# Strassen's seven block products for the value projection of a pre-norm transformer layer

**Profiler page.** The page is one execution under the profiler, slowest core; times in us unless marked ns, Lnnn a source line. Parts: engine busy times, 40 slices in busy tenths (PEclk is TensorE's granted clock), DMA queues, the critical chain, the costliest instruction groups (busy, mean ns, idle before and its releaser), DMA issues.

```text
span 1098.6 us, 19245 instructions
## 1 busy us (share of the span) xinstructions
PE 1072.4 (98%) x6385; PEld 623.0 (57%) x6385; DVE 858.7 (78%) x1720; ACT 738.0 (67%) x1446; POOL 732.5 (67%) x747
## 2 busy tenths in 40 slices
PE   7999999999999999999999999999999999999898
PEld 7644646555564655556464555646465555646477
DVE  6978787887877787787777788777778878778873
ACT  5876757676676757666675767667576766766462
POOL 2158777676877767678776767787676768776210
PEclk9999999999999999999999999999999999999999
DMA  4554545544555554455554554637465554556302
GB/s 135 108 125 85 120 108 125 118 88 108 102 109 111 123 115 99 98 116 103 108 120 110 119 93 108 124 80 126 107 121 115 95 109 96 110 96 114 75 1 76
DMA packets 354626, 115.30 MB, mean 105 GB/s; under 512 B 305888, under 2 KB 348384, under 8 KB 354528
## 3 DMA queue, kind: packets, MB, share of 16 engines
q1 hardware_dynamic: 354528, 114.08, 50.2%
HBM read 36.44 MB, written 2.10 MB: 35 GB/s over the span
## 4 chain that ended last, share of the span: by engine, by line
PE 80%; POOL 10%; DVE 3%; ACT 2%; issue 2%; DMA 2%; SPq 1%; POOLq 0%; DVEq 0%; ACTq 0%
PE psC L1137 52%; PE psS L1137 15%; PE psC L1298 12%; POOL wqk L503 3%; POOL wqk L500 3%; DMA pT<-p 2%; POOL qkT L552 1%; POOL raw L539 1%; POOL raw L533 1%; POOL raw L541 1%; DVE qk L937 1%; POOL raw L531 1%; ACT qkT L723 1%; DVE res L1023 1%; DVE p L1004 0%
## 5 line engine op out<-in xcount | busy, mean ns | idle before, releaser
L1137 PE MATMUL psC<-xb,wqk 128*128 128x512 f16 (+1 forms) x1404 | 323.6, 372 | 5.1 <-POOL wqk L503 3.3
L730 ACT ACTIVATE psS<-psS,negmax 128x128 f32<-128x128 f32 (+7 forms) x256 | 182.8, 714 | 209.4 <-DVE negmax L997 209.2
L997 DVE CUSTOM_DVE_ANT_0 psS<-psS,mask,undo_qk 128x128 f32<-128x128 f32 (+7 forms) x256 | 210.8, 823 | 122.0 <-PE psS L1137 121.7
L1137 PE MATMUL psS<-qkT 128*128 128x512 f16 (+3 forms) x1152 | 228.6, 326 | 5.2 <-DVE p L1004 2.8
L1004 DVE SCALAR_TENSOR_TENSOR p<-psS,p 128x128 f16<-128x128 f32 (+7 forms) x256 | 190.6, 752 | 50.3 <-ACT p L738 50.1
L1137 PEld LDWEIGHTS psC<-xb,wqk 128*128 128x128 f16 x1404 | 133.4, 98 | 135.2 <-issue 8.6
L1137 PE MATMUL psC<-wos,attn 128*128 128x512 f16 x768 | 203.1, 381 | 3.7 <-POOL attn L562 3.7
L1298 PE MATMUL psC<-pT,v 128*128 128x512 f16 (+3 forms) x1152 | 197.6, 326 | 1.7 <-DMA pT<-p 1.3
L1023 DVE SCALAR_TENSOR_TENSOR res<-psC,rinv,res 128x512 f32<-128x512 f32 x256 | 189.8, 747 | 10.7 <-PE psC L1137 8.3
L1137 PE MATMUL psC<-wvs,xb 128*128 128x256 f16 x1536 | 188.5, 273 | 1.3 <-POOL wvs L503 1.3
L552 POOL TENSOR_TENSOR qkT<-qk,qkT 128x512 f16<-128x512 f32 x120 | 138.9, 1158 | 71.8 <-ACT qkT L723 71.1
(11 more groups left out here) (96 smaller groups left out, 1053.2 us busy)
## 6 DMA issues: line engine op xcount, KB each, us to landing
raw<-in_L_attn_wkv SPq DMA_DIRECT2D x64, 256.0 KB, 3.4
raw<-in_L_attn_wq SPq DMA_DIRECT2D x32, 256.0 KB, 3.7
raw<-in_L_attn_wo SPq DMA_DIRECT2D x32, 256.0 KB, 3.6
pT<-p SPq DMA_TRANSPOSE x256, 3.5
res<-in_L_attn_hidden_states SPq DMA_DIRECT2D x8, 256.0 KB, 5.9
out<-res SPq DMA_DIRECT2D x8, 256.0 KB, 2.0
raw<-in_L_ffn_k SPq DMA_DIRECT2D x3, 256.0 KB, 3.5
scl<-in_L_ffn_s SPq DMA_DIRECT2D x3, 0.5 KB, 5.1
```

The costliest lines, as they stand in the source:

```text
L730: nc.scalar.activation(row, row, ACT.Exp, bias=negmax[:, n:n + 1], scale=-1.0, accum_out=rowsum[:, j % 2, n:n + 1]) \
L997: nc.vector.tensor_tensor_reduce(row, row, mask[:, S - width:S], undo_qk[:, j % 2:j % 2 + 1], 3e38, ALU.add, ALU.min, negmax[:, n:n + 1]). ...
L1137: last = nc.tensor.matmul(out_ap, w, x, start=k == 0, stop=k == len(terms) - 1)
```

**Timings so far.**

| | before |
|---|---|
| time, median of three runs | 1100.27 us (1100.05 to 1101.27) |
| span of the profiled execution | 1098.6 us |
| TensorE busy with matmuls (PE) | 1072.4 us, 98% |
| VectorE (DVE) | 858.7 us, 78% |
| ScalarE (ACT) | 738.0 us, 67% |
| GpSimd (POOL) | 732.5 us, 67% |
| transposing transfers of the probabilities | 256, 3.5 us each from issue to landing |

**Reference program.**

```python
q = jnp.einsum('bsd,de->bse', hidden_states, wq).reshape(B, S, H, DQ)
kv = jnp.einsum('bsd,de->bse', hidden_states, wkv)
k = kv[..., :H * DN].reshape(B, S, H, DN)
v = kv[..., H * DN:H * (DN + DV)].reshape(B, S, H, DV)
scores = jnp.einsum('bqhd,bkhd->bhqk', q[..., :DN], k) * scale
scores = jnp.where(causal[None, None], scores, NEG_INF)
probs = jax.nn.softmax(scores, axis=-1)
attn = jnp.einsum('bhqk,bkhd->bqhd', probs, v).reshape(B, S, H * DV)
return jnp.einsum('bse,ed->bsd', attn, wo)
```

**Patch.** For pairs 1 to 15, v is made as q and k are: seven products of a 256x128 block of weights (a block is one head's channels by half of the width) by a block of 512 tokens, each of six matmuls with the weights stationary and 512 columns streamed. The sums of token blocks that q and k use serve for v too. GpSimd makes four sums and four splits of the weights for a pair, VectorE adds six of the products into `v32` (the seventh is kept by ScalarE), ScalarE makes four high parts and GpSimd four low parts. These have channels on the partitions, so four more transposing transfers for a pair bring v back to tokens on the partitions. The tile `v` becomes double by head of a pair. Pair 0 keeps the plain product. x1 and v1 move into a block of `xb` that is no longer read, the bounds of the weights of v and of wo are found one at a time, and `rinv` comes from another form of instruction. All lists of steps, and the banks of the chains, are laid out anew: three lists for each engine (beginning, repeated middle, end). The diff is cut to the functions of v and to the first line of the new order of TensorE.

```diff
--- before.py
+++ after.py
+    x4@-1 x5@-1 x6@-1 x7@-1 s6@-2 o0@-3 s7@-2 o1@-3 pv1@-3 o2@-3 s0@-1 add0@0 o3@-3 pv0@-2 u1@0 o4@-3 s1@-1
...
         res = sb("res", [P, NT, D], F32)
-        v = sb("v", [P, 2, NT, GH * DN], F16)
...
+        kept = xb[:, B12, :, :, :].rearrange("p a b s -> p (a b s)").bitcast(F32)
+        x1, v1 = kept[:, 0:CH], kept[:, CH:2 * CH]
...
+            def load_values(h):
+                wait(sp, wv_lo, 2 if h == 2 else 0)
+                wait(sp, v_sum_lo, 3 * (h // 2 - 1))
+                for j in range(GH):
+                    sp.dma_start(raw[:, 4 + j, :].rearrange("p (c e) -> p c e", e=DN), wv_v[:, :, h + j, :]) \
+                        .then_inc(loaded["v"], 16)
...
+            def turn_values(h, n):
+                sp.wait_ge(vT_lo[n], h // 2)
+                sp.wait_ge(done["pv"], 2 * (h - GH + n // 2) + 2)
+                sp.sem_inc(turn_go, 1)
+                sp.dma_start_transpose(v[:, n // 2, n % 2, :, :], vT[:, n, :]).then_inc(v_turned[n], 16)
...
-            def split_values(g, j, n):
-                def part(w, c):
-                    return wvs[:, w, 2 * c:2 * c + 2, :].rearrange("p c e -> p (c e)")
-                first = isinstance(g, int) and g + j // GH == 0
-                c = min(n, 1)
-                src = raw[:, 4 + c, :]
-                if n == 0:
-                    wait_pair(pool, scaled[1], g, 1, j, 1)
-                    wait_pair(pool, done["v"], g, NT, j, 0)
-                if n == 2:
-                    wait_pair(pool, wv_lo, g, 3, j, 2 - 1)
-                    nc.gpsimd.tensor_tensor(src, src, raw[:, 4, :], ALU.add).then_inc(wv_sum, 1)
-                    wait_pair(pool, wv_sum, g, 1, j, 0)
-                    wait_pair(pool, done["v"], g, NT, j, 4)
...
+            def split_v_first(h):
+                i = h // 2 - 1
+                pool.wait_ge(scaled["v"], i + 2)
+                pool.wait_ge(done["v"], NT)
+                wait(pool, done["u"], 7 * i - 5)
+                src = raw[:, 4, :]
+                up(src, v_slots(HI, A11, 2), v_first_hi)
+                rest_of(src, v_slots(HI, A11, 2), v_slots(LO, A11, 2), v_first_hi, v_first_lo, i + 1)
+            def v_sums_a(h):
+                i = h // 2 - 1
+                _, _, q1, q2, k1, k2 = halves_of(4)
+                pool.wait_ge(v_first_lo, i + 1)
+                nc.gpsimd.tensor_tensor(q1, k1, q1, ALU.subtract).then_inc(v_sum_done, 1)
+                pool.wait_ge(v_sum_done, 4 * i + 1)
+                nc.gpsimd.tensor_tensor(k1, k1, k2, ALU.add).then_inc(v_sum_done, 1)
+            def v_sums_b(h):
+                i = h // 2 - 1
+                _, k, q1, q2, k1, k2 = halves_of(4)
+                wait(pool, done["u"], 7 * i)
+                up(k2, v_slots(HI, A22, 1), v_sum_hi)
+                rest_of(k2, v_slots(HI, A22, 1), v_slots(LO, A22, 1), v_sum_hi, v_sum_lo, 3 * i + 1)
+                pool.wait_ge(v_sum_lo, 3 * i + 1)
+                pool.wait_ge(v_sum_done, 4 * i + 2)
+                nc.gpsimd.tensor_tensor(k2, q1, k2, ALU.add).then_inc(v_sum_done, 1)
+                pool.wait_ge(v_sum_done, 4 * i + 3)
+                up(k, v_slots(HI, S1, 2), v_sum_hi)
+                rest_of(k, v_slots(HI, S1, 2), v_slots(LO, S1, 2), v_sum_hi, v_sum_lo, 3 * i + 2)
+            def v_sums_q(h):
+                i = h // 2 - 1
+                q, _, q1, q2, k1, k2 = halves_of(4)
+                pool.wait_ge(v_sum_done, 4 * i + 3)
+                nc.gpsimd.tensor_tensor(q2, q2, k2, ALU.subtract).then_inc(v_sum_done, 1)
+                pool.wait_ge(v_sum_done, 4 * i + 4)
+                up(q, v_slots(HI, S3, 2), v_sum_hi)
+                rest_of(q, v_slots(HI, S3, 2), v_slots(LO, S3, 2), v_sum_hi, v_sum_lo, 3 * i + 3)
...
+            def v_lo(h, n):
+                pool.wait_ge(vT_hi[n], h // 2)
+                pool.wait_ge(v_gathered[LAST[n]], h // 2)
+                parts = vT_parts(n)
+                nc.gpsimd.tensor_tensor(parts[:, :, LO, :], v32[:, AT[n], :].rearrange("p (k s) -> p k s", s=P),
+                                        parts[:, :, HI, :], ALU.subtract).then_inc(vT_lo[n], 1)
...
+            def keep_v1(h):
+                act.wait_ge(done["u"], 7 * (h // 2 - 1) + 1)
+                wait(act, v_gathered[3], h // 2 - 1)
+                nc.scalar.activation(v1, psC[:, BANK["u", h, 1], :], ACT.Copy, scale=OUT_DOWN).then_inc(v1_kept, 1)
...
+            def values_hi(h, n):
+                act.wait_ge(v_gathered[LAST[n]], h // 2)
+                wait(act, v_turned[n], 16 * (h // 2 - 1))
+                nc.scalar.activation(vT_parts(n)[:, :, HI, :], v32[:, AT[n], :].rearrange("p (k s) -> p k s", s=P),
+                                     ACT.Copy).then_inc(vT_hi[n], 1)
...
-            def v_hi(g, j, n, bank):
-                wait_pair(act, done["v"], g, NT, j, n + 1)
-                nc.scalar.activation(v[:, HI, n, :], psC[:, bank, 0:GH * DN], ACT.Copy, scale=OUT_DOWN) \
-                    .then_inc(hi_done["v"], 1)
...
+            def add_product(n, acc, first, product, at, ready):
+                if n == 5:
+                    to, base32 = acc[:, 1:4:2, :], acc[:, 1:3, :]
+                    product = product.to_broadcast([P, 2, CH])
+                elif n < 4:
+                    to, base32, product = acc[:, n - 2, :], first, product[:, 0, :]
+                elif n == 4:
+                    to, base32, product = acc[:, 2, :], acc[:, 1, :], product[:, 0, :]
+                else:
+                    to, base32, product = acc[:, n - 5, :], acc[:, n - 5, :], product[:, 0, :]
+                nc.vector.scalar_tensor_tensor(to, product, OUT_DOWN, base32, ALU.mult, ALU.add).then_inc(ready[n], 1)
...
+            def gather_values(h, n):
+                i = h // 2 - 1
+                dve.wait_ge(done["u"], 7 * i + n)
+                if n == 2:
+                    dve.wait_ge(v1_kept, i + 1)
+                    if i == 0:
+                        dve.wait_ge(t_lo, 4)
+                reused = {2: Q0, 3: Q1, 4: K0, 5: K1}.get(n)
+                if reused is not None:
+                    wait(dve, vT_lo[reused], i)
+                for earlier in {4: (3,), 5: (4,), 6: (5,)}.get(n, ()):
+                    dve.wait_ge(v_gathered[earlier], i + 1)
+                bank = BANK["u", h, n]
+                add_product(n, v32, v1, psC[:, bank:bank + 1, :], h, v_gathered)
...
-            def v_lo(g, j, n, bank):
-                wait_pair(dve, hi_done["v"], g, NT, j, n + 1)
-                nc.vector.scalar_tensor_tensor(v[:, LO, n, :], psC[:, bank, 0:GH * DN], OUT_DOWN, v[:, HI, n, :],
-                                               ALU.mult, ALU.subtract).then_inc(lo_done["v"], 1)
...
-            def invert_sums(g, j):
-                wait(dve, exp_done, g, 8, j, 8)
-                wait(dve, added, g, 8, j, 0)
-                nc.vector.reciprocal(rowinv[:, :], rowsum[:, j % 2, :]).then_inc(inverse_done, 1)
-                wait(dve, inverse_done, g, 1, j, 1)
-                wait_pair(dve, undo_ready, g, 1, j, 1)
-                nc.vector.tensor_scalar_mul(rinv[:, :], rowinv[:, :], undo_o[:, :]).then_inc(rinv_done, 1)
...
+            def invert_sums(h):
+                dve.wait_ge(exp_done, 8 * h + 8)
+                wait(dve, added, 8 * h)
+                nc.vector.reciprocal(rowinv[:, :], rowsum[:, h % 2, :]).then_inc(inverse_done, 1)
+                dve.wait_ge(inverse_done, h + 1)
+                dve.wait_ge(undo_ready, h // 2 + 1)
+                nc.vector.scalar_tensor_tensor(rinv[:, :], rowinv[:, :], undo_o[:, :], ones[:, :], ALU.mult, ALU.mult) \
+                    .then_inc(rinv_done, 1)
...
+            def value_product(h, n, bank):
+                a, b = PRODUCT[n]
+                if n == 1:
+                    pe.wait_ge(v_first_lo, h // 2)
+                elif n in (3, 4):
+                    pe.wait_ge(v_sum_lo, 3 * (h // 2 - 1) + n - 1)
+                if h == 2 and b in T_USED:
+                    pe.wait_ge(t_lo, T_USED[b])
+                terms = []
+                for d in range(2):
+                    terms += halves(lambda w: wuv[:, w, a, d, :], lambda w: xb[:, b, w, d, :])
+                chain(psC[:, bank, :], terms).then_inc(done["u"], 1)
...
-            def project_v(g, j, n, bank):
-                if isinstance(g, int) and g + j // GH == 0:
-                    if n == 0:
-                        pe.wait_ge(wv_lo, 2)
-                    pe.wait_ge(xt_lo, n + 1)
-                elif n % 4 == 0:
-                    wait_pair(pe, wv_lo, g, 3, j, 2 + n // 4 - 1)
+            def plain_v(n, bank):
+                if n == 0:
+                    pe.wait_ge(wv_lo, 2)
...
+            def values(h, c, bank):
                 for n in range(4):
-                    wait(pe, turned[n], g, 32, j, 16 * c + 16)
-                if j % GH == 0:
-                    wait_pair(pe, lo_done["v"], g, NT, j, 4 * c + 4)
+                    pe.wait_ge(turned[n], 32 * h + 16 * c + 16)
```

(309 more changed lines are left out.)

891 lines of the change are left out of this document (380 added, 511 removed).

**After the run.** Run time went down by 2.3%.

The kernel after takes 1075.33 us (median of four runs, 1074.26 to 1076.35), against 1100.51 us before in the same session: a ratio of 0.9769, 95% interval 0.9757 to 0.9781, or 25.2 us less. The profiled executions differ by 26.2 us (1098.6 to 1072.4): of the four executions of the kernel after two took some 1074.4 us and two some 1076.3 us, and the profiled one is the shortest.

The account below looks back on a forecast made before the run. The prediction took the kernel as bound by what TensorE streams. From 1100.3 us it subtracted 22 us of streaming, counting the added work as hidden, for 1078 us, with a range of 1068 to 1094 us.

Parts of the forecast that it names:

- The bound: In the stretch shown TensorE is busy 198.3 of 200 us at full clock; only less streaming shortens the kernel much.
- streaming term: TensorE's v in 15 pairs: 42 matmuls of 512 columns replace 96 of 256, saving 19 to 26 us, taken as 22.
- two estimates: Saving on v per pair on TensorE: 1.3 us by durations, 1.8 us by busy time; 19 to 26 us over 15 pairs.
- The estimate from busy times: TensorE's v at 188.5/1536 and 312.1/1308 us a matmul: 11.8 against 10.0 us a pair, 1.8 us less.
- new waits: Waits brought by the change may eat some of the gain; no size given.
- the ends: The kernel's ends, where TensorE idled more, may gain some; no size given.
- The work added elsewhere: Per pair GpSimd gains 7.5 us (89%), VectorE 1.3 us (near 83%), transposing transfers go 16 to 20; hidden if orders allow.
- The strongest way to the other side: GpSimd gets v's low parts or weights to TensorE late: 50 us turn the gain into about 1128 us; slower: chance 0.10.

**Why the prediction was right, and which of its terms were off.**

**The main cause.** The kernel got faster because TensorE, which sets the pace before and after, streams 46,080 columns less: 21,504 instead of 24,576 for v in each of 15 pairs. Measured in both directions: with these columns streamed again in the new kernel (a product of each pair done twice) it took 1092.4 us instead of 1075.3, and with as many columns left out of the old kernel that took 1084.6 us instead of 1100.6. So of the 25.2 us gained, 16 to 17 are the columns alone.

**The bound: right.** The forecast read from a busy share of 198.3 of 200 us at the full clock that only less streaming could help. In the new kernel the window from 400 to 600 us shows 199.0 of 200 us, again at a granted clock of 1.00.

**The size of the streaming term: between its two estimates, nearer the lower.** The forecast gave 19 us from durations and 26 us from busy times, and took 22, the middle, without a reason to weigh them so; that 22 came within 1.2 us is luck. Start to start, streaming fell by 20.8 us. The columns are 46,080 at 0.109 us less about 2.5 ns for 256, so 0.1065 us: 19.2 us. The 810 matmuls fewer add 810 x 2.5 ns = 2.0 us, and 15 bounds of the weights taken one at a time cost 15 x 0.028 = 0.4 us. The estimate from busy times was the bad one: it priced a matmul of 256 columns at 122.7 ns and one of 512 at 238.6, where they follow one another every 109 and 216 ns. The busy time of a group holds the tail of each chain, which the next chain covers. In a run that split 1,890 matmuls of 512 columns in two of 256 each, streaming took 4.8 us more, 2.5 ns for each matmul more, which confirms the price. The Trainium skill says in "TensorE: Matmul & The Clock Gate", section "Wait — 56ns, not 53.3ns?", that a warm matmul costs its columns at 2.4 GHz and a fixed 2.5 ns or so, 215.7 ns for 512; the trace agrees, with (5.34 - 0.379)/23 = 0.216 us.

**What the sum left out: the stops.** The forecast said only that new waits might eat some of the gain and that the ends might give some. In fact the stops of TensorE, the time between two starts beyond the usual distance, fell from 26.3 to 21.6 us. With 20.8 us of streaming and 0.7 us among the float32 matmuls that is the 26.2 us between the profiled executions; the medians differ by 25.2 us, where 22 were forecast. The old order let TensorE wait in 12 pairs for a low part of q's and k's weights from GpSimd, about 0.46 us from start to start, of which the profile shows 0.32 us as idle; in the new order this wait does not appear in the middle of the kernel. Another stop grew: ahead of one score TensorE stood 0.30 us in each of 15 pairs of the old kernel (4.5 us), and in 13 pairs of the new one it stands 0.43 us there and 0.22 us shortly before, ahead of the product with wo (8.5 us), both behind VectorE. With the columns streamed again the new kernel still was 8.1 us faster than the old one. By the trace of that run this is 5.8 us less in stops, 0.9 us less in the float32 matmuls at the two ends, and 1.4 us less streaming, for the fewer matmuls. That the new order is what removed the wait was read from the traces; no run put the old order back alone.

**The work added elsewhere: right in size, and hidden but for short stops.** GpSimd was forecast at 89% of its time and VectorE near 83%; the same window shows 176.6 and 167.3 of 200 us, 88% and 84%. The strongest way to the other side, that GpSimd gets the weights or low parts of v to TensorE late at up to 50 us, did not happen. With three quarters of the columns of these low parts and all transposing transfers of v left out from the third pair on, the kernel took 1076.2 us, the same as with them. But GpSimd does reach TensorE by a way that the forecast did not have, through VectorE. Three small instructions of VectorE (`undo_qk`, `undo_o` and `rinv`) take 0.15 to 0.23 us at their shortest, but 50 of the 80 in the new kernel take longer, up to 1.15 us, and each of the 50 ends 14 to 25 ns after the end of a GpSimd instruction. `undo_qk` takes 0.68 to 0.69 us in the 13 pairs with the two stops, and ends right behind a sum of v's weights that the change added to GpSimd; in the old kernel it took at most 0.17 us. It runs, with `rinv`, a few us ahead of the two stops. What the added sums cost by this way was not tried in a run of its own; neither they nor the splits of v's weights nor the six additions on VectorE were taken away.

**What to carry to other kernels.**

Where one engine is busy 99% of the middle of a kernel, price a change by that engine's start-to-start pace (here 216 ns for 512 columns, 109 for 256) and not by the busy time of its groups, which holds tails that overlap. Then add the work of the other engines up for one period: at 88% and 84% of a period most of it was still hidden here. Look for short stops that come back in every period as well: the wait for a low part of the weights, 0.46 us in 12 pairs, made 5.1 us, a quarter of the 20.8 us of streaming that the seven products saved. And look for a small instruction whose duration differs from place to place, here 0.15 and 0.68 us: what regularly ends just before it ends is the first candidate for what it waited for.

**What the runs showed that was not expected.**

More matmuls made the kernel faster. With each product's matmul of 512 columns split in two of 256, streaming took 4.8 us more, and yet the time fell from 1075.3 to 1072.2 us, because the stops fell from 21.6 to 15.1 us. The stops fell because VectorE's small instructions `undo_qk` and `rinv` met GpSimd at another point of its list: they took 0.39 and 0.67 us in 12 pairs where they had taken 0.68 and 0.97 us, and the stops behind them 0.06 us where they had been 0.65. The step that set this off is seen in the traces too. `undo_o` runs six us earlier. In these pairs of the kernel after it starts just ahead of a GpSimd instruction, mostly by 0.04 to 0.05 us, and takes 0.15 us (0.19 in one); with the halved matmuls it starts 0.06 to 0.08 us behind the start of that instruction in 12 pairs and takes 1.1 us. VectorE then comes half a microsecond later to the bound of the weights (at one such place 0.80 us behind TensorE's bound and not 0.23), for which GpSimd's next work waits by way of ScalarE, and so `undo_qk` meets an earlier GpSimd instruction. In one pair of the same run `undo_o` still starts 0.02 us ahead: there it takes 0.15 us, and the stops are 0.20 and 0.43 us as in the kernel after. So a tenth of a microsecond in how two engines meet, neither of them the bottleneck, decided some 6 us of stops; nothing in the halving aimed at that.

A short stop costs more than the idle time that the profile gives it: 0.32 us of idle time was 0.46 us from start to start, since the matmul before is counted as busy to its modelled end.
